# Attention scores as pairs of matmuls on two row halves, all first taps on ScalarE, and a third x2 buffer

### What does this kernel compute?

```python
# layer 0
qkv = xn @ w_qkv + b_qkv
q, k, v = jnp.split(qkv, 3, axis=2)
q = q - jnp.mean(q, axis=2, keepdims=True)
k = k - jnp.mean(k, axis=2, keepdims=True)
q2 = q * q
k2 = k * k
q2 = _l2n(q2 / (jnp.sum(q2, axis=2, keepdims=True) + 1e-07), axis=2)
k2 = _l2n(k2 / (jnp.sum(k2, axis=2, keepdims=True) + 1e-07), axis=1)
kv = jnp.einsum('bnc,bnd->bcd', k2, v)
t2 = jnp.einsum('bnc,bcd->bnd', q2, kv) / math.sqrt(N)
attn = (v + t2) @ w_ln + b_ln
# then conv 1x1 (conv1), conv 3x3 (conv2), conv 1x1 (w3), each on 96 channels
# layer 2, on x2, the output of layer 1
pooled = jnp.mean(x, axis=(1, 2))
rw = jax.nn.sigmoid(pooled @ Wr + br)
h = relu(_bn(jnp.einsum('bhwc,bcm->bhwm', x, Wk) + ...))   # 192 channels
h = _cond_dw(h, Wdw, bdw, rw)                               # 3x3 depthwise: 9 taps
```

### Which lines change?

Three parts. The scores of a group become two matmuls of 96 columns, one on rows 0 to 63 for the even tokens and one on rows 64 to 112 for the odd ones, in separate banks, rounds 0 and 2 in conv2's two banks. ScalarE makes the first tap of units 0 and 1 too. `x2_m` has three buffers instead of two, and VectorE's low parts of x2's chunks 0 and 1 move behind the taps, chunk 1 also behind the sum over k.

```diff
-        qkw = sb("qkw", [P2 + 1, 2 * C2])
+        qkw = sb("qkw", [P2 + 1, C2])
-        y1, x2_m = y1_buffers[0:C2, :, :], y1_buffers[:, 0:2, :]
+        y1, x2_m = y1_buffers[0:C2, :, :], y1_buffers[:, :, :]
...
+        def score_bank(n):
+            r, par = n // 2, n % 2
+            return banks[4 + par] if r % 2 == 0 else ring_a.bank(A_QK + r - 1 + par)
...
-            return [(n, t) for t in range(TAPS) for n in units if t > 0 or n < OTHER_UNITS]
+            return [(n, t) for t in range(1, TAPS) for n in units]
...
-        steps_at = (0,) * CHUNKS + (6, 3, 3, 4, 3, 4, 3, 3) + (2, 3, 2, 3, 4, 7)
+        steps_at = (0,) * CHUNKS + (6, 3, 3, 4, 3, 4, 3, 3) + (2, 3, 2, 3, 5, 4)
...
                 depthwise_at(back, BY_PROJECT + 2)
-                x2_low_part(f, 0)
                 if back is not None:
                     l3_low_part(back, 0)
                 depthwise_at(back, BY_PROJECT + 3)
...
                     depthwise_at(back, BY_PROJECT + 5)
-                x2_low_part(f, 1)
+                x2_low_part(f, 0)
                 if back is None:
                     prepare_experts()
                 norms_begin(attn)
+                x2_low_part(f, 1)
...
-                    for m in range(2):
-                        i = 2 * n + m
-                        last = nc.tensor.matmul(bank[:, m * 2 * C2:(m + 1) * 2 * C2], xcm[:, i * 128:(i + 1) * 128],
-                                                qkw[:, :], start=True, stop=True)
-                    last.then_inc(qk_done, 1)
+                    for m in range(4):
+                        i = 4 * r + m
+                        for par, rows in enumerate((slice(0, ODD_AT), slice(ODD_AT, P2 + 1))):
+                            last = nc.tensor.matmul(score_bank(2 * r + par)[:, m * C2:(m + 1) * C2],
+                                                    xcm[rows, i * 128:(i + 1) * 128], qkw[rows, :], start=True, stop=True)
+                            if m == 3:
+                                last.then_inc(qk_done, 1)
...
                         if k == CHUNKS and f is not None:
                             h1a_rows(f, expand_beside[k][0])
+                            after(act, stored, 16 * STORES * f)
+                            act.wait_ge(h1b_ready, H1B_WRITES * (f + 1))
+                            first_tap(f, 0)
...
                     first_tap(back, 2)
                     first_tap(back, 3)
+                    first_tap(back, 1)
...
-                    if m >= 2:
-                        act.wait_ge(x2l_ready, PCHUNKS * f + m - 1)
+                    if m >= Y1_BUFFERS:
+                        act.wait_ge(x2l_ready, PCHUNKS * f + m - Y1_BUFFERS + 1)
...
-                scores_out(attn, range(4, 8))
-                if back is not None:
+                if back is not None:
+                    l1_out(f, (2,))
+                scores_out(attn, range(4, 8))
+                if back is None:
+                    l1_out(f, (2,))
+                else:
                     finish_unit(back, 4)
-                l1_out(f, (2,))
```

More of the change, by code:

```diff
@@ L142, in conv_chain_kernel @@
         pick = sb("pick", [C2, P2], F32R)
-        mask_token = sb("mask_token", [P2 + 1, 2])
         mask_half = sb("mask_half", [128, 2])
@@ L226, in conv_chain_kernel @@
         bn_fold = scratch(C + 1, P2 + 1)
-        wqk = scratch(P2 + 1, C2)
         wv_t, p1, p1b = scratch(C, C + 1), scratch(C, C2 + 1), scratch(C, C2 + 1)
@@ L273, in conv_chain_kernel @@
         tap_step, x2_read = sem("tap_step"), sem("x2_read")
-        A_XT, A_QK, A_G, A_M2, A_XQ = 0, 4, 12, 13, 14
+        one_placed = sem("one_placed")
+        A_XT, A_QK, A_G, A_M2, A_XQ = 0, 4, 8, 9, 10
         ring_a = Ring(banks[0:2], [(xcm_ready, 4, n + 1) for n in range(4)]
-                      + [(squared, 16, 2 * n + 2) for n in range(8)]
+                      + [(squared, 16, 2 * n + 2) for n in (2, 3, 6, 7)]
                       + [(gt_ready, 2, 2), (w1_ready, 1, 1)]
@@ L345, in last_unit @@
             return taps, dst[:, 0:rows, :], c
-        LAST_STEPS = in_turn(0, 1) + in_turn(3) + in_turn(4) + in_turn(5)
+        FIRST_TAPS = (0, 2, 3, 1, 4, 5)
+        LAST_STEPS = [(n, 0) for n in (0, 1)] + in_turn(0, 1) + in_turn(3) + in_turn(4) + in_turn(5)
         def last_value(n, t):
@@ L488, in _ @@
                 step(nc.vector.memset(tile[:], 0.0))
-            step(nc.vector.memset(mask_token[:, :], 1.0))
-            step(nc.vector.memset(mask_token[0:ODD_AT, 1:2], 0.0))
-            step(nc.vector.memset(mask_token[ODD_AT:P2, 0:1], 0.0))
             step(nc.vector.memset(tok[:, :, :, ONE_AT], 1.0))
-            step(nc.vector.memset(tok[:, :, 1, X_AT - SPARE:X_AT], 0.0))
+            step(nc.vector.memset(tok[:, :, 1, X_AT - SPARE:X_AT], 1.0))
             step(nc.vector.memset(xcm[C2:P2 + 1, :], 1.0))
@@ L513, in _ @@
                 step(nc.vector.tensor_scalar(bn_fold[:, at:at + C], ident[0:C + 1, 0:C], inv0[:, 0:1], None, ALU.mult))
-            step(nc.vector.tensor_copy(bn_fold[:, P2:P2 + 1], ident[0:C + 1, C:C + 1]))
-            step(nc.vector.tensor_copy(bn_fold[0:C, P2:P2 + 1], shift96[0:C, L0:L0 + 1]), "bn_fold")
+            for at in (C, P2):
+                step(nc.vector.tensor_copy(bn_fold[:, at:at + 1], ident[0:C + 1, C:C + 1]))
+                step(nc.vector.tensor_copy(bn_fold[0:C, at:at + 1], shift96[0:C, L0:L0 + 1]), "bn_fold")
             for at in (0, ODD_AT):
@@ L522, in _ @@
             step(nc.vector.tensor_scalar(qk_mean[:, :], qk_mean[:, :], -1.0 / C, None, ALU.mult))
-            step(nc.vector.tensor_tensor(wqk[:, :].rearrange("p (s c) -> p s c", s=2), qk,
+            step(nc.vector.tensor_tensor(qkw[:, :].rearrange("p (s c) -> p s c", s=2), qk,
                                          columns(qk_mean[:, :], 0, [[1, 2], [0, C]]), ALU.add))
-            for par in range(2):
-                step(nc.vector.tensor_scalar(qkw[:, par * C2:(par + 1) * C2], wqk[:, :], mask_token[:, par:par + 1], None, ALU.mult))
             dve.wait_ge(prep_pe, 4)
@@ L701, in depthwise @@
                     if s == 0:
-                        after(dve, stored, 16 * STORES * image)
                         dve.wait_ge(h1b_ready, H1B_WRITES * (image + 1))
[L705 to L709, removed]
-                    else:
[L711 to L714, removed]
+                    if t == 1:
+                        dve.wait_ge(tap1_ready, UNITS * image + FIRST_TAPS.index(n) + 1)
+                    else:
+                        dve.wait_ge(tap_step, step_value(image, n, t - 1))
+                    nc.vector.scalar_tensor_tensor(out=dst, in0=tap_input(n, t), scalar=weight,
+                                                   in1=dst, op0=ALU.mult, op1=ALU.add).then_inc(tap_step, 1)
             def depthwise_last(chosen):
@@ L721, in depthwise_last @@
                     if t == 1 and n >= OTHER_UNITS:
-                        dve.wait_ge(tap1_ready, (UNITS - 2) * LAST + n - 2)
+                        dve.wait_ge(tap1_ready, UNITS * LAST + n - 2)
                     if t == 0:
@@ L818, in x2_low_part @@
                 rows = slice(m * ROWS, (m + 1) * ROWS)
-                nc.vector.tensor_tensor(x2_l[:, rows, :], x2_m[:, m % 2, :].rearrange("p (j w) -> p j w", w=W),
+                nc.vector.tensor_tensor(x2_l[:, rows, :], x2_m[:, m % Y1_BUFFERS, :].rearrange("p (j w) -> p j w", w=W),
                                         x2_h[:, rows, :].bitcast(F32), ALU.subtract).then_inc(x2l_ready, 1)
@@ L870, in iteration @@
                     nc.vector.memset(tok[:, :, :, ONE_AT], 1.0)
+                    nc.vector.memset(tok[:, :, 1, X_AT - SPARE:X_AT], 1.0).then_inc(one_placed, 1)
                 depthwise_at(back, BY_PROJECT)
@@ L936, in last_iteration @@
                 x2_low_part(f, 2)
-                depthwise_at(back, BY_PROJECT + 4, steps=slice(3, None))
-                depthwise_at(back, BY_PROJECT + 5, steps=slice(0, 1))
+                depthwise_at(back, BY_PROJECT + 4, steps=slice(3, 4))
+                depthwise_at(back, BY_PROJECT + 4, steps=slice(4, None))
                 mean_out(f)
                 x2_low_part(f, 3)
-                depthwise_at(back, BY_PROJECT + 5, steps=slice(1, 4))
+                depthwise_at(back, BY_PROJECT + 5, steps=slice(0, 2))
                 route(f)
-                depthwise_at(back, BY_PROJECT + 5, steps=slice(4, None))
+                depthwise_at(back, BY_PROJECT + 5, steps=slice(2, None))
                 mix_weights(f)
@@ L1220, in transpose_x @@
                         pe.wait_ge(x_loaded, 16 * X_LOADS * (image + 1))
+                        after(pe, one_placed, image)
                     bank = ring_a.take(pe, image, A_XT + n)
@@ L1226, in transpose_x, with attention_scores @@
                     last.then_inc(xt_done, 1)
[L1228 to L1233, removed]
-                    for m in range(2):
-                        i = 2 * n + m
```

(39 more changed lines are left out.)

### What did one profiled run look like?

How to read it: one execution, slowest core, us unless ns; L and a number is a source line. 1 busy time by engine, 2 the same in 40 slices (tenths; PEclk the granted TensorE clock), 3 DMA queues, 4 the chain that set the end, 5 groups by cost and what they waited for, 6 DMA issues and landing times.

```text
span 1055.5 us, 14771 instructions
## 1 busy us (share of the span) xinstructions
PE 979.3 (93%) x4598; PEld 625.8 (59%) x4598; DVE 864.2 (82%) x1231; ACT 473.1 (45%) x813; POOL 94.3 (9%) x120
## 2 busy tenths in 40 slices
PE   5689869999999999999999999999999999987986
PEld 4456656666665675666665576666665676654624
DVE  6762568999599968999599968999599977998980
ACT  2311435355633645355533646355533646334522
POOL 0210003001300003001300003001200013000000
PEclk9799979999999999999999999999999999999998
DMA  5242815176534665175534666175534666145315
GB/s 73 51 124 48 146 31 134 38 124 136 119 82 84 114 133 144 36 122 126 129 82 79 110 134 151 36 122 120 129 88 74 110 135 154 36 84 118 71 31 102
DMA packets 129520, 104.48 MB, mean 99 GB/s; under 512 B 97903, under 2 KB 98772, under 8 KB 129492
## 3 DMA queue, kind: packets, MB, share of 16 engines
q1 hardware_dynamic: 129492, 104.14, 48.0%
HBM read 10.82 MB, written 6.29 MB: 16 GB/s over the span
## 4 chain that ended last, share of the span: by engine, by line
PE 55%; DVE 20%; issue 10%; SPq 8%; DMA 4%; ACT 2%; DVEq 0%; ACTq 0%
PE bank L1307 26%; DVE dwa L713 9%; PE bank L1287 5%; PE bank L1339 4%; PE bank L1313 4%; SPq L1015 3%; PE bank L1354 3%; DMA y_parts<-a_parts 3%; PE bank L1355 3%; DVE dwa L729 2%; PE bank L1277 2%; PE bank L1323 2%; DVE dwb L729 2%; SPq L1055 2%; PE bank L1342 1%
## 5 line engine op out<-in xcount | busy, mean ns | idle before, releaser
L713 DVE SCALAR_TENSOR_TENSOR dwa<-h1a,dyn,dwa 128x1024 f32<-128x1024 f32 x224 | 280.9, 1277 | 1.0
L1307 PE MATMUL bank<-y_parts,w_l 128*96 128x512 f32 x576 | 151.2, 407 | 0.0
L1307 PE MATMUL bank<-y_parts,w_h 128*96 128x512 f32 x576 | 147.6, 400 | 0.0
L713 DVE SCALAR_TENSOR_TENSOR dwb<-h1b,dyn,dwb 128x1024 f32<-128x1024 f32 x112 | 142.9, 1276 | 0.5
L1339 PE MATMUL bank<-a_parts,wt_h 128*112 128x512 f32 x384 | 117.4, 414 | 14.6 <-DMA y_parts<-a_parts 12.5
L1307 PEld LDWEIGHTS bank<-y_parts,w_l 128*96 128x96 f32 x576 | 91.6, 163 | 61.1 <-issue 21.4
L1307 PEld LDWEIGHTS bank<-y_parts,w_h 128*96 128x96 f32 x576 | 92.9, 161 | 44.3
L1339 PEld LDWEIGHTS bank<-a_parts,wt_h 128*112 128x112 f32 x384 | 64.1, 175 | 50.1 <-issue 28.4
L1164 POOL TENSOR_TENSOR y_low<-y,y_parts 96x512 fp32r<-96x512 f32 x56 | 67.3, 1202 | 224.6 <-DVE y L767 224.6
L1157 POOL TENSOR_TENSOR tok<-tok,u 128x1536 f32<-128x1536 f32 x8 | 22.4, 2804 | 566.5 <-DVE u L628 566.5
L1287 PE MATMUL bank<-xq,w_cur 97*96 97x512 f32 x128 | 68.0, 613 | 3.7 <-DVE y L767 3.7
(11 more groups left out here) (268 smaller groups left out, 1655.6 us busy)
## 6 DMA issues: line engine op xcount, KB each, us to landing
y_parts<-y_parts SPq DMA_DIRECT2D x32, 396.0 KB, 3.5
y_parts<-a_parts SPq DMA_DIRECT2D x64, 198.0 KB, 3.0
y_parts<-a_parts SPq DMA_DIRECT2D x64, 197.6 KB, 3.5
tok<-in_x_dram SPq DMA_DIRECT2D x48, 192.0 KB, 4.9
y_parts<-y_low SPq DMA_DIRECT2D x64, 132.0 KB, 3.3
a_parts<-a_parts SPq DMA_DIRECT2D x128, 66.0 KB, 2.5
x_even<-y_parts SPq DMA_DIRECT2D x32, 198.0 KB, 3.7
x_odd<-y_parts SPq DMA_DIRECT2D x32, 198.0 KB, 4.0
```

The source lines that it names most:

```text
L713: nc.vector.scalar_tensor_tensor(out=dst, in0=tap_input(n, t), scalar=weight, in1=dst, op0=ALU.mult, op1=ALU.add).then_inc(tap_step, 1)
L1307: nc.tensor.matmul(bank[0:C2, :], wgt[:, t, :], y1_parts[:, part, rows, cols], start=part + t == 0, stop=False)
```

### What were the times without the change?

| | before |
|---|---|
| median of 3 runs | 1057.41 us (1055.5 to 1058.46) |
| profiled execution, time | 1057.32 us |
| profiled execution, span | 1055.5 us |
| busy in the span: PE, DVE, ACT | 979.3 us (93%), 864.2 us (82%), 473.1 us (45%) |
| mean granted TensorE clock | 0.978 |
| one turn, part in conv2, 408 to 424 us: PE, DVE busy | 15.69, 14.98 of 16.00 us |
| same turn, 424 to 453 us: PE, DVE busy | 29.00, 28.96 of 29.00 us |
| same turn, 453 to 485 us: PE, DVE busy | 31.33, 31.47 of 32.00 us |
| same turn, 485 to 495 us: PE, DVE busy | 8.93, 9.28 of 10.00 us |

### What happened to the run time?

New time over old: 1.009, so slower.

The changed kernel takes 1067.33 us (median of 5 runs, 1063.85 to 1071.37) against 1057.41 us before: a ratio of 1.009, 95% interval 1.0069 to 1.0111. The change makes the kernel slower by 0.9%, 9.9 us.

A forecast was written before the change was run, and what follows sets the result against it. The bound was VectorE's taps, chunk 1's low part, then the sync queue feeding layer 3. A turn's terms, 1.1 - 1.6 - 1.4 + 1.95, came to about zero; gains at both ends made 1054 us, likeliest 1053, range 1045 to 1060 us.

The forecast's parts named there:

- Layer 3 hangs on that low part through the queue: VectorE's low part of x2's chunk 1 releases the sync queue's copies; TensorE waits 1.07 us for them before layer 3's chunk 1.
- The paired scores save TensorE 2 to 3 us a turn, which become a longer wait at layer 3's chunk 1: TensorE's scores, 6.2 us a turn, lose 2 to 3 us side by side, which turn into waiting at layer 3.
- ScalarE's first tap ahead of conv1's last slope delays VectorE's taps by 1.1 us: At conv1's end VectorE waits for ScalarE, which makes unit 0's first tap earlier: about +1.1 us a turn.
- Two first taps fewer, 1.6 us; the sum over k in front, 1.95 us: On VectorE, two first taps of 0.81 us go; the sum and its small addition ahead of chunk 1's low part add 1.95 us.
- VectorE's idle time in conv2, 1.4 us, is used up: VectorE's idle time in conv2, about 1.4 us, was to be used up: -1.4 us a turn for chunk 1's low part.
- strongest way to the other side: Conv2's idle time isn't used up, copies come 1.4 us later in six turns, about 1063 us; slower had chance 0.20.
- A turn grows by no more than the low part's delay: Turn length follows chunk 1's low part as long as TensorE keeps up; with terms about zero, a turn stays as it is.
- 2 us from the first image's scores, which stand bare on the path, and 1 to 2 us from the last turn: Outside the six full turns: scores give about 2 us; the last turn, its low part not behind the sum, 1 to 2 us.

### Why was the prediction wrong?

The main cause of the loss is the place of one VectorE instruction. The subtraction that makes the low part of x2's chunk 1 was moved behind the attention's sum over k (1.95 us). The sync queue waits for it before it copies x2's first half, and copies layer 3's neighbour rows only after that. With this one low part put back ahead of the sum, the changed kernel took 1054.4 us instead of 1067.3 us; with the same move made in the kernel before, that one went from 1058.0 to 1073.3 us.

Point by point:

- *Layer 3 hangs on that low part through the queue.* Right. In six kernels layer 3's chunk 1 starts 10.4 to 11.1 us behind the issue of x2's first copy.
- *The paired scores save TensorE 2 to 3 us a turn, which become a longer wait at layer 3's chunk 1.* Right in that a turn gets no shorter: the kernel before with the paired scores alone took 1059.3 us against 1058.1 us. The saving is smaller, 1.6 us a turn from start to start, and most of it turned up elsewhere: in that kernel the projection waits 1.25 us in each full turn for ScalarE, and the wait at layer 3's chunk 1 grew by only 0.1 to 0.6 us.
- *ScalarE's first tap ahead of conv1's last slope delays VectorE's taps by 1.1 us.* Right: they start 1.1 us later in the turn (19.25 instead of 18.11 us after its start), as VectorE's wait before conv1's last output grew from 1.17 to 2.30 us.
- *Two first taps fewer, 1.6 us; the sum over k in front, 1.95 us.* Right: the sum's two instructions measured 1.75 and 0.18 us, and with their gaps chunk 1's low part starts 1.8 to 2.0 us later in the turn where only the order is changed.
- *VectorE's idle time in conv2, 1.4 us, is used up.* This is the step that failed. 1.0 us of it is VectorE's idle time in the stretch from 408 to 424 us (14.98 of 16.00 us busy). It was the end of the wait of 1.17 us before conv1's last output, which lies ahead of the taps and is the very wait that the change makes longer. Only the 0.38 us before conv2's last output were there to be used, and they were used up. With that the sum is 1.1 - 1.6 - 0.4 + 1.95, about +1.0 us a turn and not zero; the low part was measured 1.02 us later in the turn. The prediction named this as its strongest way to the other side, with 1063 us. That this is close to the profiled 1063.85 us is in part luck, as it left out the clock and counted gains at both ends that did not come in full.
- *A turn grows by no more than the low part's delay.* This missed TensorE's clock. The wait before layer 3's chunk 1 grew from about 1 us to between 2.3 and 2.8 us. Behind it TensorE ran at 1.2 GHz for 3 to 4 us in three of six full turns: two of these lasted 2.0 and 2.2 us longer than before and the third, the first full turn, 0.7 us, while turns without it lasted 0.6 to 1.2 us longer.
- *2 us from the first image's scores, which stand bare on the path, and 1 to 2 us from the last turn.* The first did not come: the loop starts only 0.1 us earlier. VectorE was still clearing tiles when those scores were done, and its sum over k came right behind that, before and after. So TensorE's saving became a longer wait there, 10.6 us for GpSimd instead of 7.0 us. Its rows, VectorE's timeline and TensorE's wait before, then VectorE's timeline after:

```profile
28.38 0.12 DVE L553 MEMSET h1b<- 128x68 f32 x1
28.53 1.75 DVE L623 TENSOR_REDUCE s<-tok 128x32 f32<-128x1536 f32 x1
```

```profile
PE bank L1248 <- POOL tok L1157: 7.0, 1, 7.0
```

```profile
28.18 0.12 DVE L555 MEMSET h1b<- 128x68 f32 x1
28.33 1.75 DVE L625 TENSOR_REDUCE s<-tok 128x32 f32<-128x1536 f32 x1
```

- *A gain that the prediction did not place.* 1.9 us were gained by the start of the first full turn, nearly all in the turn ahead of it, which has no back image. There VectorE waits for ScalarE's reading of the scores before its sum over k, and the sum starts 1.6 us earlier in the turn. With x2's low part put back ahead of the sum it starts as early, so the order of the low parts is not what gives this. It may be the scores' gain, met one image later, but that is not shown: with the paired scores alone that turn holds some 10 us at 1.2 GHz, where the kernel before has some 3 us. From the last turn came no gain but 0.8 us of loss.

The parts of the profiled execution add up: -1.9 us up to the first full turn, +7.6 us in six turns, +0.8 us from there to the end, 6.5 us in all. The median of the five runs lies 3.5 us above that one. Their mean clocks are 0.968 to 0.971 against 0.970 in the profiled one; by my estimate the 0.968 of the median run is worth some 2 us (0.002 of 1062 us), and the rest stays open.

The parts of the change by themselves: the paired scores give nothing that can be measured (ratio 1.0007, interval 0.9994 to 1.0021). ScalarE's first taps give 14 us in the kernel with the late low part, 1081.6 against 1067.3 us; much of that is the wait before layer 3, which is 3.9 to 4.1 us without them, and the low clock behind it. They were not taken back where the low part is early. The late low part costs 13 to 15 us. Without the last, the change is a gain of 0.43% (interval 0.26 to 0.6%). The third buffer and the new place of chunk 0's low part were not run alone.

### What carries over to other kernels?

Before a small instruction moves on an engine with slack, look for who waits for it: here a 0.7 us subtraction released an in-order DMA queue that fed TensorE ten microseconds later. Idle time that is to absorb a delay must lie behind the delay and in front of the consumer, and that has to be read from the rows with their releasers, not from the busy share of a stretch. Where one queue serves several consumers, moving a copy only moves the wait, so count the whole queue.

### What did the runs show of the hardware?

- An idle stretch of TensorE can cost more than its length. Behind waits of 3.9 to 4.1 us before layer 3's chunk 1 the clock fell to 1.2 GHz in six of six full turns, behind waits of 2.8 to 2.9 us (the kernel before with the late low part) in four of six, behind waits of 2.3 to 2.8 us (the changed kernel) in three of six, and behind waits of 2.5 to 3.6 us for x2 (x2's first half copied last) in six of six; one wait of 2.75 us was followed by 4.9 us at a clock of 1.00, and one of 2.59 us by 4.2 us at 0.59. Behind waits of 0.8 to 1.5 us there it never fell, but behind one of 1.44 us for x, in another place of the turn, it was at 0.51 for 7 us. Length alone does not decide.
- Two fp32 matmuls on two row halves (64 and 49 rows, 96 columns each, separate banks) gain far less than a factor of two. From start to start 32 such instructions take 1.96 us, 61 ns each, where 16 instructions of 192 columns took 2.83 us, 177 ns each. My estimate, if half the columns take half the time: 2.83 us without overlap, 1.42 us at full overlap. The Trainium skill, "TensorEngine Tiling (Array Packing)", "Restrictions and Gotchas", says that different row tiles cannot access the same bank at the same time; the kernel keeps them in separate banks, and no run here tried one. The weight loads of these 32 instructions take 1.86 us of that time, so it may be they that set the pace; no run here took them away.
